# Nearest rows by maxima of 64 segments, norms in row strips of TensorE, and a table prepared in quarters

## The chip, the cores and the metric

The kernel runs on one core of a Trainium2 chip. Its time is the device time of one execution in microseconds. The engines are TensorE (PE in the profile), VectorE (DVE), ScalarE (ACT), GpSimd (POOL) and SyncE (SP), each with its own instruction stream; they order their work with semaphores. DMAs are issued from the streams of SP, ACT and POOL.

## The reference

`x` is 4096 x 128 and `adj` 4096 x 4096, both fp32. Four graph layers follow each other, each added to its input and normalized by rows. Only the first touches the change:

```python
def _lap_mul(A, x):
    d = 1.0 / jnp.sqrt(jnp.sum(A, axis=-1))
    return d[:, None] * (A @ (d[:, None] * x))
z = leaky_relu(_lap_mul(A, x) @ W1 + b1, 0.1)
sq = jnp.sum(z * z, axis=-1)
d2 = jnp.maximum(sq[:, None] + sq[None, :] - 2.0 * (z @ z.T), 0.0)
S = jnp.exp(-jnp.sqrt(d2 + 1e-10) / 2.0)
S = jnp.where(ranks_of(-S) < 4, S, 0.0)     # the 4 nearest rows of each row
out = _lap_mul(S + A, x) @ W2 + b2
```

The second layer is a masked attention of 4 heads, the third two hops `silu((adj @ x) @ W + b)`, the fourth `adj @ (scale * (adj @ (x @ weight)))`.

## The kernel before

Rows are worked on in 32 blocks of 128 (`NB`) and 8 chunks of 512 (`NCH`). First `adj` is read, transposed on PE, split into two fp16 halves and stored as 32 tiles of 2 MB. A product with `adj` (`product(k)`) walks the 8 chunks; each takes four tiles (quarters q = 0 to 3) of 24 matmuls, and each quarter needs its part of the operand (`x_ready`) and its tile in one of the four 2 MB slots of `tiles`.

Between the first product (K_AGG1) and the second (K_AGG2) lies the search for the four nearest rows. For each block PE computes `z @ z.T - sq/2` into all eight PSUM banks (`keys`, L808 to L821): per bank three fp16 matmuls of the split operand and one bf16 matmul with K=3 that adds the norms in three parts, which lie on the partitions 0 to 2 of `sq3`. ScalarE copies the block in four groups of 1024 columns into `key_rows` (L1100), two buffers in the slots 2 and 3 of `tiles`. VectorE takes the eight largest of 4096 keys with `max` (L1455, MAX8) and their places with `max_index` (L1460, MATCH_VALUE_LOAD and FIND_INDEX8). After the last block, `keep_places`, the distances, their roots and exponentials (L1477 to L1483 on VectorE, L1113 to L1118 on ScalarE), the degrees and the scaling of x (`scale_x`, L1249, with the fp16 split at L1241 and L1242) follow each other; ScalarE then stores the scaled x as a table in DRAM (`gtab`, L1120).

GpSimd waits for that table and gathers, block by block, the four near rows of each row by indirect DMA (L620), with a copy of the block's indices ahead (L615). VectorE weighs and adds them (`sum_near`, L1405 and L1407) and counts `u_ready`; PE adds four blocks' sums to a chunk's result (`add_near`, L758) after the third quarter of the next chunk, and applies the weights (`weigh`, L740). SP issues the tile loads of the product (L455): the tiles 0 and 1 of chunk 0 when the first product is over, the tiles 2 and 3 when the search is over, and then each when its slot has been used.

## Time and profile before

| | us |
|---|---|
| median of 3 runs (3095.28 to 3101.1) | 3098.47 |
| the profiled execution | 3102.47 |
| its span, first to last instruction | 3100.7 |
| PE / VectorE / ScalarE / GpSimd busy | 2762.3 / 1896.8 / 1025.2 / 883.1 |
| mean granted clock of PE, of full speed | 0.952 |

The page divides the span into 40 slices of 77.5 us. The search lies in slices 8 to 11, where VectorE is at 9 of 10 and no DMA moves. Busy time of PE is that of overlapping matmuls, so a PE that is always busy need not be at its peak; the starts of matmuls in the timeline tell its pace. "issue" stands for time in which an engine waited for nothing that the profile shows.

### The profile page before, as it was taken

To read this page: it belongs to the slowest core of one execution; us is meant where nothing else is said; L and a number is where in the kernel's file an instruction comes from. 1 tells how busy PE (TensorE), PEld (TensorE's weight loads), DVE (VectorE), ACT (ScalarE), POOL (GpSimd) and SP (SyncE) were. 2 spreads that over 40 slices of the span, in tenths; PEclk is the share of its full clock that TensorE was granted. 3 is DMA by queue.
4 is the path that set the end of the run, shared out by engine and by line. 5 is a ranking of instruction groups with operands and counts; after the bars stand their busy time and mean duration, and the time that the engine had idled before them with its cause. 6 is when DMAs were issued, how large, how long until landed. Compare 5 with 4: busy or idle time off the path is not lost.

```text
span 3100.7 us, 42461 instructions
## 1 busy us (share of the span) xinstructions
PE 2762.3 (89%) x15717; PEld 1352.3 (44%) x15717; DVE 1896.8 (61%) x3808; ACT 1025.2 (33%) x1207; POOL 883.1 (28%) x1234
## 2 busy tenths in 40 slices
PE   4567897999689687999999999999999999999998
PEld 4455443222134342444545444444454444444444
DVE  7898726899934558768686868686842324430022
ACT  3344301444300064454545454545466011110000
POOL 2000000000047500566656566656576000000000
PEclk7688998999889899999999999999999999999999
DMA  9899993000089520211111111111211897979797
GB/s 347 329 389 386 373 394 154 0 0 0 27 339 406 230 112 38 75 56 71 65 55 66 55 65 55 66 69 52 86 59 66 329 390 301 389 308 386 304 402 295
DMA packets 69222, 588.37 MB, mean 190 GB/s; under 512 B 7456, under 2 KB 15648, under 8 KB 38992
## 3 DMA queue, kind: packets, MB, share of 16 engines
q1 hardware_dynamic: 51200, 505.43, 41.5%
q10 hardware_dynamic: 12944, 71.31, 6.1%
q0 software_dynamic: 4928, 9.61, 1.0%
q8 instruction: 96, 1.57, 0.2%
q14 instruction: 54, 0.44, 0.0%
HBM read 509.78 MB, written 76.55 MB: 189 GB/s over the span
## 4 chain that ended last, share of the span: by engine, by line
PE 57%; DVE 15%; issue 12%; DMA 9%; POOL 5%; ACT 2%; DVEq 0%; POOLq 0%; ACTq 0%
PE PS L671 9%; PE PS L672 8%; PE PS L673 8%; DVE near L1520 7%; PE PS L960 6%; DMA adjT_tiles<-tiles 5%; PE PS L873 5%; PE PS L938 5%; PE PS L942 4%; POOL adj_rows L620 3%; PE PS L974 3%; DMA adj_rows<-in_adj_dram 2%; PE PS L664 2%; PE PS L855 2%; DVE tiles L1511 2%
## 5 line engine op out<-in xcount | busy, mean ns | idle before, releaser
L1520 DVE CUSTOM_DVE_ANT_0 near<-PS,tiles 128x512 bf16<-128x512 f32 x1024 | 670.1, 687 | 194.9 <-PE PS L873 191.9
L643 POOL TENSOR_TENSOR work<-work 128x256 f32<-128x256 f32 x512 | 364.7, 749 | 388.3 <-PE PS L960 364.2
L643 POOL TENSOR_TENSOR maskb<-maskb 128x256 f32<-128x256 f32 x504 | 366.5, 764 | 204.9 <-PE PS L960 191.3
L873 PE MATMUL PS<-R,qst 128*128 128x512 f16 x1024 | 355.7, 388 | 73.0 <-DVE rs_part L1520 67.3
L671 PE MATMUL PS<-tiles,XA 128*128 128x512 f16 x976 | 376.1, 385 | 36.7 <-issue 26.4
L938 PE MATMUL PS<-qst,R 128*128 128x256 f16 x2048 | 397.0, 276 | 2.8 <-ACT work L1168 1.6
L942 PE MATMUL PS<-identb,tiles 128*128 128x256 bf16 x2048 | 396.6, 276 | 0.0
L1168 ACT ACTIVATE work<-PS,zero 128x1024 f32<-128x1024 f32 x256 | 279.4, 1114 | 290.7 <-PE PS L942 289.9
L672 PE MATMUL PS<-tiles,XA 128*128 128x512 f16 x976 | 375.2, 384 | 0.0
L673 PE MATMUL PS<-tiles,XA 128*128 128x512 f16 x976 | 374.2, 383 | 0.0
L1168 ACT ACTIVATE maskb<-PS,zero 128x1024 f32<-128x1024 f32 x256 | 279.4, 1114 | 274.2 <-PE PS L942 272.9
L664 PE MATMUL PS<-ident,tiles 128*128 128x128 f32 x1024 | 176.6, 339 | 126.9 <-DVE tiles L1228 106.1
L938 PEld LDWEIGHTS PS<-qst,R 128*128 128x128 f16 x2048 | 196.0, 99 | 135.3 <-ACT work L1168 32.5
L615 POOL COPY idx_st<-near 128x4 uint32 (+1 forms) x32 | 7.5, 234 | 835.2 <-DMA scaled_x_rows<-R 835.0
L873 PEld LDWEIGHTS PS<-R,qst 128*128 128x128 f16 x1024 | 92.1, 97 | 335.2 <-DVE rs_part L1520 265.0
L664 PEld LDWEIGHTS PS<-ident,tiles 128*128 128x128 f32 x1024 | 152.1, 177 | 150.8 <-DVE tiles L1228 127.7
L942 PEld LDWEIGHTS PS<-identb,tiles 128*128 128x128 bf16 x2048 | 202.6, 99 | 25.4
L1031 ACT ACTIVATE tiles<-PS 128x512 f16<-128x512 f32 x256 | 142.2, 600 | 176.9 <-DMA adjT_tiles<-tiles 94.2
L1063 ACT ACTIVATE work<-PS 128x512 f32<-128x512 f32 x48 | 28.6, 596 | 516.4 <-PE PS L673 458.9
L1228 DVE SCALAR_TENSOR_TENSOR tiles<-PS,tiles 128x512 f16<-128x512 f32 x256 | 163.4, 685 | 33.3 <-ACT tiles L1031 31.8
L1100 ACT ACTIVATE tiles<-PS 128x1024 f32<-128x1024 f32 x128 | 123.1, 1027 | 176.3 <-DVE idx L1460 138.0
L671 PE MATMUL PS<-tiles,maskb 128*128 128x512 f16 x464 | 175.9, 379 | 0.0
(228 smaller groups left out, 3739.3 us busy)
## 6 DMA issues: line engine op xcount, KB each, us to landing
tiles<-adjT_tiles SPq DMA_DIRECT2D x168, 2048.0 KB, 9.9
tiles<-in_adj_dram SPq DMA_DIRECT2D x32, 2048.0 KB, 10.4
adjT_tiles<-tiles ACTq DMA_DIRECT2D x32, 2048.0 KB, 7.5
adj_rows<-in_adj_dram SPq DMA_DIRECT2D x30, 2048.0 KB, 7.7
maskb<-in_adj_dram SPq DMA_DIRECT2D x2, 2048.0 KB, 11.1
R<-adjT_tiles SPq DMA_DIRECT2D x2, 2048.0 KB, 10.7
query_chunks<-work SPq DMA_DIRECT2D x6, 512.0 KB, 2.6
qst<-query_chunks SPq DMA_DIRECT2D x6, 512.0 KB, 3.3
```

What stands on the lines that cost most here:

```text
L643: pool.tensor_tensor(even[:, pr, part], even[:, pr, part], odd[:, pr, part], ALU.add).then_inc(paired, 1)
L664: ins = pe.transpose(bank(c % TURN)[:, b * P:(b + 1) * P], src, ident[:, :])
L671: pe.matmul(y, x_hi, t_hi, start=start, stop=False, skip_group_check=True)
L672: pe.matmul(y, x_hi, t_lo, start=False, stop=False, skip_group_check=True)
L673: return pe.matmul(y, x_lo, t_hi, start=False, stop=stop, skip_group_check=True)
L873: pe.matmul(ring_slot("score", c, qb, h, t), qst[:, q % 2, h, qb * P:(qb + 1) * P], kst[:, h, t * CH:(t + 1) * CH], start=True, stop=True) ...
L938: pe.matmul(dst[:, i * 2 * P:(i + 1) * 2 * P], kst[:, h, kb * P:(kb + 1) * P], qst[:, c % 2, h, half * 2 * P:(half + 1) * 2 * P], start=(i ...
L942: ins = pe.matmul(dst.rearrange("p (h b q) -> p b h q", h=2, b=2)[:, i, :, :], masks[:, c % 2, 2 * half + i, kb * P:(kb + 1) * P], identb[ ...
L960: ins = pe.matmul(head_rows(6, h), V[:, kb * F + C * h:kb * F + C * (h + 1)], weights_of(g, h), start=(kb == 0), stop=(kb == NB - 1), skip ...
L1168: act.activation(expo[g % 4][:, pr, :], PS[:, (2 + 2 * pr) * CH:(4 + 2 * pr) * CH], ACT.Exp, bias=zero1[:, :], scale=ATT_SCALE / SPLIT ** ...
L1228: dve.scalar_tensor_tensor(tiles16[:, 2 + q % 2, 1, c, :], bank(c % 4), SPLIT, tiles16[:, 2 + q % 2, 0, c, :], ALU.mult, ALU.subtract)\
L1520: dve.tensor_tensor_reduce(out=junk[:, n % 2, :], in0=bank(n % 2), in1=mask_of(b)[:, t * CH:(t + 1) * CH], scale=1.0, scalar=-3.0e38, op0= ...
```

## The change

Each block's 4096 keys are seen as 64 segments of 64. VectorE takes the maximum of each segment with one reduce, the eight largest of the 64 maxima and their places, and sorts the four best segments by place (`list_segments`). SP stores every block of keys in DRAM (`store_key_row`, four buffers), GpSimd fetches the four segments of each row back by indirect DMA (`fetch_segments`), and VectorE searches the 256 candidates two blocks later (`search`, `LAG`). `key_rows` takes all four slots of `tiles`, so all four tiles of chunk 0 are loaded when their slots come free at the end of the search.

The norms `sq3` are made on all 128 partitions and `ones3` has 128; PE adds the norms of four banks first, with K=3 matmuls in four row strips (`tile_position`), then the three products of each bank. It waits for copies by half a block.

The work between search and table is done in four quarters of 8 blocks: three of them within the search loop, the last behind it. The loops of SP, ACT, DVE and POOL over blocks are written out. GpSimd gathers with the indices where they lie, without the copy. The diff, cut to its core (removed lines that the functions above show are left out):

```diff
@@ -33,6 +33,12 @@
+KROWS = 4
+SEG = 64
+NSEG = N // SEG
+LAG = 2
+BPQ = NB // TQ
+CPQ = NCH // TQ
...
@@ -206,20 +213,31 @@
...
-        sq3 = maskb[0:JD, 0, :]
...
+        sq3 = maskb[:, 0, :]
+        ones3 = sb("ones3", [P, P], bf16)
+        sel3 = sb("sel3", [P, JD])
...
+        cand = work[:, 0:KROWS * K_NEAR * SEG].rearrange("p (s n c) -> p s n c", s=KROWS, n=K_NEAR)
+        segmax = work[:, 2 * CH:2 * CH + 2 * NSEG].rearrange("p (s g) -> p s g", s=2)
...
+        seg_row = work[:, 3 * CH + 16:3 * CH + 16 + KROWS * 8].bitcast(u32).rearrange("p (s n) -> p s n", s=KROWS)
...
+        row_base = sb("row_base", [P, 1])
...
+        key_rows = [tiles[:, i, :] for i in range(KROWS)]
...
@@ -498,10 +518,18 @@
+            def store_key_row(b):
+                s = b % KROWS
+                sp.wait_ge(keys_copied, (b + 1) * NG)
+                if b >= KROWS:
+                    sp.wait_ge(cand_in[s], 16 * K_NEAR * (b // KROWS))
+                sp.dma_start(krow_d[s].rearrange("(p g) c -> p (g c)", g=NSEG), key_rows[s]).then_inc(krows_out[s], 16)
+            for b in range(NB):
+                store_key_row(b)
             for q in range(TQ):
-                slot_free(K_AGG2, 0, q)
-                if q >= 2:
-                    sp.wait_ge(near_found, NB)
+                sp.wait_ge(krows_out[q], 16 * (NB // KROWS))
+                sp.wait_ge(rows_listed, NB - KROWS + q + 1)
                 load_tile(0, q)
...
@@ -609,27 +638,37 @@
...
-                pool.tensor_copy(idx_st[:, s, :], near_idx[:, ds(b * K_NEAR, K_NEAR)])\
-                    .then_inc(idx_staged, 1)
-                pool.wait_ge(idx_staged, b + 1)
...
+            def fetch_segments(b):
+                s = b % KROWS
+                pool.wait_ge(rows_listed, b + 1)
+                pool.wait_ge(krows_out[s], 16 * (b // KROWS + 1))
+                if b >= KROWS:
+                    pool.wait_ge(near_found, b - KROWS + 1)
+                for n in range(K_NEAR):
+                    pool.indirect_dma_start(
+                        out=cand[:, s, n, :], out_offset=None, in_=krow_d[s][:, :],
+                        in_offset=bass.IndirectOffsetOnAxis(ap=seg_row[:, s, n:n + 1], axis=0),
+                    ).then_inc(cand_in[s], 16)
+            for b in range(NB):
+                fetch_segments(b)
+            pool.wait_ge(table_out, 16 * TQ)
+            def gather(b):
+                s = b % BPC
+                if b >= BPC:
+                    pool.wait_ge(u_ready, b - BPC + 1)
                 for n in range(K_NEAR):
                     pool.indirect_dma_start(
                         out=gat[:, s, n, :], out_offset=None, in_=gtab[:, :],
...
+                        in_offset=bass.IndirectOffsetOnAxis(
+                            ap=near_idx[:, b * K_NEAR + n:b * K_NEAR + n + 1], axis=0),
                     ).then_inc(rows_gathered[s], 16)
...
-                    pool.wait_ge(rows_gathered[s], i * (16 * K_NEAR))
...
+            for b in range(NB):
+                gather(b)
...
@@ -749,7 +788,7 @@
-                    pe.matmul(PS[0:JD, 6 * CH:7 * CH], neg_half[:, :], sqz[:, s, :], start=True,
+                    pe.matmul(bank(6), neg_half[:, :], sqz[:, s, :], start=True,
...
@@ -807,18 +846,21 @@
-                for g in range(NG):
+                for half in range(2):
                     if not first:
-                        pe.wait_ge(keys_copied, b * NG + (g + 1 - NG))
-                    for h in range(GRP // CH):
-                        o = g * GRP + h * CH
+                        pe.wait_ge(keys_copied, b * NG + (2 * half + 2 - NG))
+                    for r in range(4):
+                        o, strip = (4 * half + r) * CH, slice(C * r, C * r + JD)
+                        pe.matmul(PS[:, o:o + CH], ones3[strip, :], sq3[strip, o:o + CH], start=True, stop=False,
+                                  skip_group_check=True, tile_position=(C * r, 0))
+                    for r in range(4):
+                        o = (4 * half + r) * CH
                         hi, lo = (part[:, o:o + CH] for part in zT)
-                        pe.matmul(PS[:, o:o + CH], z_hi, hi, start=True, stop=False)
-                        pe.matmul(PS[:, o:o + CH], z_hi, lo, start=False, stop=False)
-                        pe.matmul(PS[:, o:o + CH], z_lo, hi, start=False, stop=False)
-                        ins = pe.matmul(PS[:, o:o + CH], ones3[:, :], sq3[:, o:o + CH], start=False,
-                                        stop=True)
-                    ins.then_inc(keys_ready, 1)
+                        pe.matmul(PS[:, o:o + CH], z_hi, hi, start=False, stop=False, skip_group_check=True)
+                        pe.matmul(PS[:, o:o + CH], z_hi, lo, start=False, stop=False, skip_group_check=True)
+                        ins = pe.matmul(PS[:, o:o + CH], z_lo, hi, start=False, stop=True, skip_group_check=True)
+                        if r % 2 == 1:
+                            ins.then_inc(keys_ready, 1)
...
@@ -1092,33 +1134,50 @@
+            def keys(b):
+                s = b % KROWS
+                if b >= KROWS:
+                    act.wait_ge(rows_listed, b - KROWS + 1)
+                    act.wait_ge(krows_out[s], 16 * (b // KROWS))
                 for g in range(NG):
                     act.wait_ge(keys_ready, b * NG + (g + 1))
                     act.activation(key_rows[s][:, g * GRP:(g + 1) * GRP], PS[:, g * GRP:(g + 1) * GRP],
                                    ACT.Copy).then_inc(keys_copied, 1)
+            def weights_near(q):
+                part = slice(q * BPQ * K_NEAR, (q + 1) * BPQ * K_NEAR)
+                act.wait_ge(d_near, q + 1)
+                act.activation(near_t[:, part], near_s[:, part], ACT.Sqrt, bias=zero1[:, :]).then_inc(s_near, 1)
+                act.wait_ge(s_near, 2 * q + 1)
+                act.activation(near_s[:, part], near_t[:, part], ACT.Exp, scale=-0.5, bias=zero1[:, :])\
+                    .then_inc(s_near, 1)
+            def root_near(q):
+                part = slice(q * BPQ, (q + 1) * BPQ)
+                act.wait_ge(deg2_ready, q + 1)
+                act.activation(deg[:, part], rdeg2[:, part], ACT.Sqrt, bias=zero1[:, :]).then_inc(deg2_root, 1)
+            def store_table(q):
+                part = slice(q * N // TQ, (q + 1) * N // TQ)
+                act.wait_ge(x_scaled, CPQ * (q + 1))
+                act.dma_start(gtab[part, :].rearrange("(b p) f -> p b f", p=P), by_block(scaled_x[:, part]))\
+                    .then_inc(table_out, 16)
             act.wait_ge(y_ready, NCH)
             act.wait_ge(y_copied, NCH)
...
+            for b in range(NB):
+                keys(b)
+                for q in range(TQ - 1):
+                    if b == BPQ * q + 12:
+                        weights_near(q)
+                    if b == BPQ * q + 14:
+                        root_near(q)
+                    if b == BPQ * q + 17:
+                        store_table(q)
+            store_table(TQ - 2)
+            weights_near(TQ - 1)
+            root_near(TQ - 1)
+            store_table(TQ - 1)
...
@@ -1278,6 +1319,10 @@
+            link(dve.tensor_reduce(sel3[:, :], ident[:, :].rearrange("p (r i) -> p i r", r=4)[:, 0:JD, :], X_AX, ALU.add))
+            link(dve.max(top8[:, 0, :], ident[:, :]))
+            link(dve.max_index(idx8[:, 0, :], top8[:, 0, :], ident[:, :]))
+            link(dve.tensor_scalar(row_base[:, :], idx8[:, 0, 0:1], float(NSEG), None, ALU.mult))
...
@@ -1445,45 +1490,88 @@
...
+            def list_segments(b):
+                s, r = b % 2, b % KROWS
+                dve.wait_ge(keys_copied, (b + 1) * NG)
+                link(dve.tensor_reduce(segmax[:, s, :], key_rows[r].rearrange("p (g c) -> p g c", c=SEG),
+                                       X_AX, ALU.max))
+                link(dve.max(top8[:, s, :], segmax[:, s, :]))
+                link(dve.max_index(idx8[:, s, :], top8[:, s, :], segmax[:, s, :]))
+                link(dve.tensor_scalar(seg_neg[:, s, 0:K_NEAR], idx8[:, s, 0:K_NEAR], -1.0, None, ALU.mult))
+                link(dve.max(seg_of[:, b, :], seg_neg[:, s, :]))
+                dve.tensor_scalar(seg_row[:, r, 0:K_NEAR], seg_of[:, b, 0:K_NEAR], -1.0, row_base[:, 0:1],
+                                  ALU.mult, ALU.add).then_inc(rows_listed, 1)
+            def search(b):
+                r = b % KROWS
+                dve.wait_ge(cand_in[r], 16 * K_NEAR * (b // KROWS + 1))
+                found = cand[:, r, :, :].rearrange("p n c -> p (n c)")
+                link(dve.max(key_of[:, b, :], found))
+                dve.max_index(pos_of[:, b, :], key_of[:, b, :], found).then_inc(near_found, 1)
+            def near_block(ap):
+                return ap.rearrange("p (b n) -> p b n", n=K_NEAR)
+            def place_near(q):
+                part = slice(q * BPQ, (q + 1) * BPQ)
+                pl, pt, sp_, st = (t[:, part, :] for t in (place, place_t, spot, seg_step))
+                seg = seg_of[:, part, :]
+                ns = near_block(near_s[:, :])[:, part, :]
+                dve.wait_ge(near_found, (q + 1) * BPQ)
+                mark(dve.scalar_tensor_tensor(ns, key_of[:, part, 0:K_NEAR], -2.0 / SPLIT ** 2,
+                                              over_features(sqn[:, part], BPQ, K_NEAR), ALU.mult, ALU.add))
+                mark(dve.tensor_copy(sp_, pos_of[:, part, 0:K_NEAR]))
+                mark(dve.tensor_tensor(st, seg[:, :, 0:JD], seg[:, :, 1:K_NEAR], ALU.subtract))
                 settle()
...
+                dve.tensor_scalar(ns, ns, 0.0, 1e-10, ALU.max, ALU.add).then_inc(d_near, 1)
+                mark(dve.tensor_scalar(st, st, float(SEG), -float(SEG), ALU.mult, ALU.add))
+                mark(dve.scalar_tensor_tensor(pl, seg[:, :, 0:1].to_broadcast([P, BPQ, K_NEAR]), -float(SEG), sp_,
+                                              ALU.mult, ALU.add))
+                settle()
+                for i in range(JD):
+                    link(dve.scalar_tensor_tensor(pt, sp_, float((i + 1) * SEG),
+                                                  st[:, :, i:i + 1].to_broadcast([P, BPQ, K_NEAR]),
+                                                  ALU.is_ge, ALU.mult))
+                    link(dve.tensor_tensor(pl, pl, pt, ALU.add))
+                link(dve.tensor_copy(near_block(near_idx[:, :])[:, part, :], pl))
+            def sum_near_weights(q):
+                part = slice(q * BPQ, (q + 1) * BPQ)
+                ns = near_block(near_s[:, :])[:, part, :]
+                dve.wait_ge(s_near, 2 * q + 2)
+                link(dve.tensor_reduce(rdeg2[:, part], ns, X_AX, ALU.add))
+                dve.tensor_tensor(rdeg2[:, part], rdeg2[:, part], rowsum[:, part], ALU.add).then_inc(deg2_ready, 1)
+                link(dve.tensor_scalar(ns, ns, SPLIT ** 2, None, ALU.mult))
+            def scale_near(q):
+                part = slice(q * BPQ, (q + 1) * BPQ)
+                dve.wait_ge(deg2_root, q + 1)
+                link(dve.reciprocal(rdeg2[:, part], deg[:, part]))
+                for j in range(q * CPQ, (q + 1) * CPQ):
+                    dve.tensor_tensor(by_block(scaled_x[:, j * CH:(j + 1) * CH]), by_block(xres[:, j * CH:(j + 1) * CH]),
+                                      over_features(rdeg2[:, j * BPC:(j + 1) * BPC]), ALU.mult).then_inc(x_scaled, 1)
+                dve.wait_ge(x_scaled, (q + 1) * CPQ)
+                for j in range(q * CPQ, (q + 1) * CPQ):
+                    split(K_AGG2, j, scaled_x[:, j * CH:(j + 1) * CH])
+            link(dve.memset(seg_neg[:, :, :], -1.0e9))
+            for b in range(NB):
+                list_segments(b)
+                if b >= LAG:
+                    search(b - LAG)
+                for q in range(TQ - 1):
+                    if b == BPQ * q + 9:
+                        place_near(q)
+                    if b == BPQ * q + 11:
+                        sum_near_weights(q)
+                    if b == BPQ * q + 13:
+                        scale_near(q)
+            for b in range(NB - LAG, NB):
+                search(b)
+            place_near(TQ - 1)
+            sum_near_weights(TQ - 1)
+            scale_near(TQ - 1)
             product(K_AGG2)
```

## Rows read from the trace of the kernel before

**Rows 1.** Search stretch: busy us (records) of PE, PEld, DVE, ACT, POOL; clock; DMA share; GB/s.
```profile
556.00:837.00 281.00, 264.12 (x984) 73.81 (x981) 276.48 (x154) 118.78 (x124) 0.00 (x0) 0.99 0.00 0
```

**Rows 2.** Groups of the search: count, busy us, mean ns, idle before them.
```profile
L1455 DVE MAX8 top<-tiles 128x8 f32<-128x4096 f32 x10 | 44.2, 4421 | 0.0
...
L1100 ACT ACTIVATE tiles<-PS 128x1024 f32<-128x1024 f32 x40 | 38.3, 1027 | 50.4 <-DVE idx L1460 47.0 <-PE PS L819 3.3
```

**Rows 3.** Timeline of the search: start us, duration us, engine, line.
```profile
554.79 4.43 DVE L1455 MAX8 top<-tiles 128x8 f32<-128x4096 f32 x1 [15.68 <-ACT tiles L1100]
...
618.48 4.42 DVE L1455 MAX8 top<-tiles 128x8 f32<-128x4096 f32 x1
...
620.92 0.39 PE L816 MATMUL PS<-R 128*128 128x512 f16 x1
...
621.67 0.38 PE L819 MATMUL PS<-maskb,ones 3*128 3x512 bf16 x1
...
621.99 0.39 PE L816 MATMUL PS<-R 128*128 128x512 f16 x1
```

**Rows 4.** Timeline of the tail; the last line is from the chain.
```profile
841.75 4.42 DVE L1460 FIND_INDEX8 idx<-top,tiles 128x8 uint32<-128x4096 f32 x1
...
849.14 0.29 DVE L1480 TENSOR_REDUCE rdeg<-near 128x32 f32<-128x128 f32 x1 [2.18 <-ACT near L1115]
...
852.43 0.69 DVE L1242 SCALAR_TENSOR_TENSOR XA<-R,XA 128x512 f16<-128x512 f32 x1
...
855.14 0.59 PE L671 MATMUL PS<-tiles,XA 128*128 128x512 f16 x1 [26.38 <-issue]
...
858.86 16.16 DMA scaled_x_rows<-R
```

**Rows 5.** Timeline of GpSimd's gathers, and of VectorE beside one of them.
```profile
880.98 0.20 POOL L615 COPY idx_st<-near 128x4 uint32<-128x4 uint32 x1
...
881.96 0.97 POOL L620 DMA_INDIRECT adj_rows<-scaled_x_rows,idx_st  x1 [0.79 <-POOL idx_st L615]
...
959.13 1.44 POOL L620 DMA_INDIRECT adj_rows<-scaled_x_rows,idx_st  x1 [0.30 <-issue]
...
960.12 0.49 DVE L1405 TENSOR_SCALAR adj_rows<-adj_rows,near 128x128 f32<-128x128 f32 x1 [0.38 <-DVE xres L1369]
```

**Rows 6.** GpSimd's gather line: ns min/median/max, first and last start, landing.
```profile
L620 POOL DMA_INDIRECT adj_rows<-scaled_x_rows,idx_st x128: 943/952/1448, 876.2 to 1064.5; - x128
...
DMA to landing us min/median/max: 2.5/6.4/8.0
```

**Rows 7.** Timeline of PE in the product behind the search.
```profile
905.45 2.08 PE L758 MATMUL PS<-ident,adj_rows 128*128 128x128 f32 x8 [11.86 <-DVE adj_rows L1407]
...
1053.09 0.38 PE L673 MATMUL PS<-tiles,XA 128*128 128x512 f16 x1
...
1053.30 1.05 PE L740 MATMUL PS<-w_sb,work 128*128 128x128 f32 x8
...
1069.03 2.08 PE L758 MATMUL PS<-ident,adj_rows 128*128 128x128 f32 x8 [14.67 <-DVE adj_rows L1407]
```

**Rows 8.** Groups of VectorE before the search, forms kept apart.
```profile
L1234 DVE TENSOR_REDUCE rs_part<-tiles 128x4096 f32 x24 | 105.9, 4413 | 1.8 <-DVE XA L1242 1.4 <-DVE fscale L1312 0.3
...
L1304 DVE SCALAR_TENSOR_TENSOR bq<-bq,keep 128x4 f32<-128x4 f32 x1 | 0.2, 164 | 0.0
```

**Rows 9.** Timeline of PE in the attention: one set of column strips.
```profile
1702.06 1.06 PE L960 MATMUL PS<-maskb,XA 128*32 128x512 f32 x8
```

**Rows 10.** A stretch of the product (columns of Rows 1), and the page's DMA issues.
```profile
970.00:1000.00 30.00, 29.08 (x141) 13.80 (x139) 12.68 (x31) 0.78 (x2) 21.49 (x26) 1.00 1.00 403
...
adjT_tiles<-tiles ACTq DMA_DIRECT2D x32, 2048.0 KB, 7.5
```

**Rows 11.** Two stretches of the attention's start (columns of Rows 1).
```profile
1150.00:1200.00 50.00, 39.70 (x137) 16.71 (x136) 36.66 (x111) 26.31 (x39) 0.00 (x0) 1.00 0.08 32
...
1200.00:1250.00 50.00, 36.95 (x117) 14.24 (x116) 39.39 (x126) 19.27 (x27) 0.00 (x0) 0.78 0.13 46
```

More of the change, by code:

```diff
@@ L148, in graph_layers_kernel @@
     adjT = nc.dram_tensor("adjT_tiles", (NCH * TQ * P, 2 * TC * CH), f16).ap()
+    krow_d = [nc.dram_tensor(f"key_segments{i}", (P * NSEG, SEG), f32).ap() for i in range(KROWS)]
     gtab = nc.dram_tensor("scaled_x_rows", (N, F), f32).ap()
@@ L332, in graph_layers_kernel @@
         keys_copied = sem("keys_copied")
+        rows_listed = sem("rows_listed")
+        krows_out = [sem(f"krows_out{i}") for i in range(KROWS)]
+        cand_in = [sem(f"cand_in{i}") for i in range(KROWS)]
         near_found = sem("near_found")
```

107 lines of the change are left out of this document (18 added, 89 removed).

## The prediction

> **What bounds the kernel now.** I read the page for the whole, then the windows and the groups of the search stage, then its timeline, and last the waits of the product behind it.
>
> The search runs from PE's first key matmul at 539.2 us to PE's first matmul of the next product at 855.1 us. In it VectorE is busy for 276.5 of 281 us and moves nothing by DMA [rows 1]. One block of 128 rows costs VectorE a MAX8 of 4.42 us and a FIND_INDEX8 of 4.42 [rows 2, 4]; the first MAX8 starts at 554.79 and the one seven blocks later at 618.48, 9.10 us a block [rows 3]. The 0.26 us left are a match load and two small copies; nothing is idle. PE is nearly as full: four matmuls to a bank take 1.07 us (816 at 620.92 to 816 at 621.99), so eight banks are 8.6 us [rows 3]. Removing VectorE's load alone could thus win only half a microsecond a block.
>
> Behind the last FIND_INDEX8 (begun 841.75, over at 846.17) a serial tail runs: PE starts at 855.1, the table is stored at 858.9, it lands 16.2 us later, and GpSimd's first gather starts at 876.2 [rows 4]. Then 128 gathers of 0.95 us with 0.30 between them run to 1064.5, and the first of each block waits 0.79 behind a copy of the indices of 0.20, 0.98 a block in all [rows 5, 6]. PE needs the first four blocks' sums at 893 and gets them at 905.45; it waits 14.67 us more for the last, to 1069.03 [rows 7]. So the stretch 539 to 1069 is one chain: search, tail, gathers.
>
> **VectorE in the search.** No row has a MAX8 over 64 or 256 elements. A TENSOR_REDUCE of 4096 takes 4.413 us [rows 8] and one of 128 takes 0.286 [rows 4]: 1.04 ns an element and 0.15 fixed, which MAX8's 4.42 fits. So 64 elements are 0.22 us and 256 are 0.42. The ends are the 0.15 of a copy of 4 elements and the 0.29 of the 128 elements for the first, 0.29 and 0.69 (a 512-element operation) for the second; I take the line through them.
> - Listing a block: the reduce over 4096 is 4.41, MAX8 0.22, match load and FIND_INDEX8 0.3, three small operations at 0.16 [rows 8], gaps between dependent operations 0.4: 5.8 us.
> - Searching 256 candidates: 0.42 + 0.5 + gaps 0.2 = 1.1 us.
> - A quarter's table work, three times inside the search: 14 small operations at 0.16 to 0.19 and their gaps, 2.8 us; three more, 0.6; reciprocal 0.2, two scalings of 0.69 and two splits of 1.15, the longer half of each again 0.69, with gaps [rows 4], 4.1: together 7.5 us.
> The list of block 31 ends after 32 x 5.8 + 30 x 1.1 + 3 x 7.5 = 241 us. That is an average of 7.6 us a block, against 9.1.
>
> **PE in the search.** In the product behind the search matmuls of this size follow each other at 0.215 us (L673 at 1053.09, the next at 1053.30) [rows 7], so three are 0.65; the K=3 one costs the other 0.42 of each 1.07, of which 0.32 lie between its start and the next [rows 3]. Now 24 matmuls are 5.2 us. Four norms side by side in row strips: in the attention four column strips in fp32 (eight records of 512 columns) take 1.06 us together [rows 9], 0.13 a record where a single fp16 matmul of as many columns has 0.215, so strips do overlap. I take 0.5 us for four with the change of shape on both sides (ends 0.32 and 4 x 0.32), twice a block: 6.2 us, at most 7.7. VectorE stays the bound, and even serial strips would cost almost nothing. PE comes to the first block after a pause and will run it at half pace as it does now: 24 x 0.43 + 2 = 12.3 us, so the last group is copied at about 552.6 and VectorE starts 2 us sooner than its 554.8 of now [rows 3].
>
> **The other queues.** ScalarE copies 4 x 1.03 us a block [rows 2] and at two blocks of a quarter waits for VectorE and loads function tables; four row buffers let it be three blocks ahead, so VectorE does not see it, and PE's short stalls there are covered by its 1.4 us a block of slack. SP stores 2 MB a block. The nearest row is the store of a tile, 7.5 us to landing, and at the 403 GB/s that the DMA engines carry 2 MB take 5.2 us [rows 10]: below 7.6. GpSimd issues four fetches: 4 x 1.25 = 5.0 us, below 7.6 [rows 5]. A list is ready at t, its last fetch issued at t + 4.0, landed 6.4 later (2.5 to 8.0) [rows 6]: t + 10.4, while the search for it comes after two more lists, at t + 14 or so. The cover is some 4 us; were it gone, the pace would be (latency + 6.9) / 3.
>
> **The tail.** 552.7 + 241 = 794 for the last list. Nothing hides the last fetch: 10.4 us more, then a search of 1.1: 805.5, where 846.2 stood. The chain through roots and exponentials keeps its length (8.9 us to the splits), because the two crossings to ScalarE and its table loads do not shrink with the columns: PE resumes its fourth quarter at 814.5. It has done the first three quarters of chunk 0 before that, since the slots of the tiles come free with lists 28 to 31 and x is ready for them. The last quarter of the table is stored after two scalings, at about 812; a quarter of 16.2 us is 4.1, the unloaded end of the landings 2.5, and I take 6: first gather 818.5, against 876.2.
>
> **The gathers and the product.** The copy goes: the indices are read where they lie. From the first gather to PE's first addition were 29.3 us (876.2 to 905.45), less three copies of 0.98: 26.4, so 845. PE itself reaches that point at 814.5 + 20.7 + 2 = 837 and stalls 8 us. From there to the end of its matmuls PE took 149 us (905.45 to 1054.35) [rows 7]; less small stalls of 2.4, 146.5: 991.5. GpSimd, 188.4 us between first and last gather, less 31 x 0.98: 158, and the 4.5 from there to PE: 981. DMA: 25 tiles of 2.1 MB (32 less the four of chunk 0 and three of chunk 1, loaded ahead) and 8.4 MB of gathers at 403 GB/s [rows 10], 151 us from 820: 971 and one quarter of 5.2. So GpSimd hands the bound to PE, and the chain that ended at 1069 ends at about 991.5: 77.5 us less.
>
> **Small additions.** Four VectorE operations at the start, where VectorE paces the transposes: +1.3. A larger fill on GpSimd and wider weights for the norm sums: +0.5 (0 to 1.5). The epilogue's operations on 128 partitions, not 3, have the same columns: nothing.
>
> Sum: the profiled execution took 3102.5 us (span 3100.7); 3102.5 - 77.5 + 1.8 = 3026.8. It lies 4.0 above the median of the runs: forecast 3023 us.
>
> **The rivals.**
> - *Gathers still bound* (10%). For: the waits name the gathers. If the copy's time comes back as a wait of GpSimd elsewhere, 5.9 us a block from 818.5 ends at 1011: 3043. Against: the copy and 0.78 behind it are plain in every block [rows 5].
> - *Fetches come late* (16%). A gather took up to 1.448 us [rows 6], and VectorE has a TENSOR_SCALAR of 0.49 us beside one that ran from 959.13 to 960.57 [rows 5]; the search now runs many such small operations, and stores of 2 MB queue beside the fetches. If the latency is 20 us the pace is (20 + 6.9) / 3 = 9.0 and the search keeps its length: the gain is the tail and the copies, 3023 + 45 = 3068. It decides above 16 us of latency. The Trainium skill (SBUF — State Buffer, SBUF: two separate sides) says that VectorE's two-port modes, which tensor_scalar can enter, lock GpSimd out of descriptor writing while tensor_reduce does not. By it only the small operations and splits would delay fetches, which the pair that overlaps in [rows 5] agrees with.
> - *PE's clock falls* (7%, the slower side). PE now idles about 1.4 us in every block. At the 1.2 GHz level a matmul's pitch is 0.43 and a block 24 x 0.43 + 2 = 12.3 us, PE then paces the search, and 32 of them end at 933, not 794: 3160. It turns slower than before when the pace passes 10 us, that is when PE has the low level for over half of the stage. For: with PE busy 37 of 50 us the granted clock was 0.78. Against: busy 39.7 of 50 it was 1.00, and 0.99 in the search now [rows 1, 11]; PE would be busy for 80%. The Trainium skill (TensorE: Matmul & The Clock Gate, A second HAM failure mode) describes such a fall where PE pauses shortly between groups of matmuls as it cycles through PSUM banks; no row of this search shows it.
> - *The strips run one after another* (5%): 7.7 us for PE, 3026. *Small operations are cheaper than my line* (part of the forecast): 0.4 us a block, 3010.
>
> **How the numbers follow.** The forecast holds with 62%, its own range 3003 to 3040; late fetches 16%, gathers 10%, strips 5%, clock 7%. The range to 3068 takes in the first three; below, 2998 allows for a search at 7.0 us a block. About 0.2% (6 us) is what a measurement can tell. All cases but the clock, and a small share of the late fetches, are faster: 90%; within 0.2% 3%; slower 7%.
>
> **What would show it.** Right: MAX8 on tiles gone, list blocks 7 to 8 us apart, PE's norm starts less than 0.1 us apart, no wait of VectorE for candidates before the last block, first gather of table rows near 818, gather pitch 1.25 with nothing between blocks, PE's last wait for sums small. Wrong: VectorE waiting for the fetches each block, a granted clock well below 1 in the search, or gathers longer than 1.0 us.

## The result, and the profile after

| | before | after |
|---|---|---|
| median of the runs timed together, us | 3097.12 (4 runs) | 3005.11 (3000.05 to 3008.17, 4 runs) |
| ratio | 1 | 0.970, 95% interval 0.9683 to 0.9717 |
| the profiled execution, us | 3102.47 | 3000.05 |
| its span, us | 3100.7 | 2998.2 |
| VectorE / GpSimd busy, us | 1896.8 / 883.1 | 1818.5 / 994.1 |

The change takes 92 us off; the forecast was 75. A second set of five runs of the changed kernel gave 3004.83 (ratio 0.9705, interval 0.9687 to 0.9723).

Kernels are compared below by one length, the **stage**: from TensorE's first matmul of the search (its wait for `maskb`) to the first `weigh` behind the last addition of near rows. Before it runs from 539.17 to 1075.31, 536.1 us; after from 534.94 to 975.17, 440.2 us (439.2 in the profile of the second set). That is 95.9 us: 70.8 up to the end of VectorE's work on the last block's keys (846.17, and 771.16 for the last list), 4.5 from there to the first gather, and 20.6 behind it. The start of the stage itself moved between 534 and 544 us in kernels whose work up to there is alike, so the stages here and in the experiments compare distances from the start and no absolute times.

The window of the search after (busy us and records of PE, PEld, DVE, ACT, POOL; clock; DMA share; GB/s), which answers [rows 1]:
```profile
545.00:750.00 205.00, 188.49 (x986) 73.90 (x984) 196.71 (x347) 133.19 (x140) 107.30 (x114) 0.98 0.87 341
```
VectorE is still the fullest, 96%, but the DMA engines, idle before, now carry 341 GB/s beside it.

The timeline of VectorE over one block after (start, duration), which answers [rows 3]:
```profile
596.09 4.40 DVE L1496 TENSOR_REDUCE work<-tiles 128x64 f32<-128x4096 f32 x1
600.52 0.23 DVE L1498 MAX8 top<-work 128x8 f32<-128x64 f32 x1
600.79 0.09 DVE L1499 MATCH_VALUE_LOAD idx<-top,work 128x8 f32 x1
600.86 0.22 DVE L1499 FIND_INDEX8 idx<-top,work 128x8 uint32<-128x64 f32 x1
601.12 0.17 DVE L1500 TENSOR_SCALAR work<-idx 128x4 f32<-128x4 uint32 x1
601.32 0.17 DVE L1501 MAX8 work<-work 128x8 f32<-128x8 f32 x1
601.53 0.23 DVE L1502 TENSOR_SCALAR work<-work,row_base 128x4 uint32<-128x4 f32 x1
601.67 0.42 DVE L1509 MAX8 work<-work 128x8 f32<-128x256 f32 x1
602.12 0.09 DVE L1510 MATCH_VALUE_LOAD work<-work 128x8 f32 x1
602.20 0.42 DVE L1510 FIND_INDEX8 work<-work 128x8 uint32<-128x256 f32 x1
602.54 4.40 DVE L1496 TENSOR_REDUCE work<-tiles 128x64 f32<-128x4096 f32 x1
```
From reduce to reduce 6.45 us, where MAX8 to MAX8 was 9.10: the list is 5.58 of it and the search of the candidates 0.87. Nothing waits.

The timeline of PE over one block after:
```profile
691.61 0.40 PE L854 MATMUL PS<-maskb,ones 3*128 3x512 bf16 x4
691.94 0.39 PE L859 MATMUL PS<-R 128*128 128x512 f16 x1
...
694.32 0.38 PE L861 MATMUL PS<-R 128*128 128x512 f16 x1
694.63 0.40 PE L854 MATMUL PS<-maskb,ones 3*128 3x512 bf16 x4
694.96 0.39 PE L859 MATMUL PS<-R 128*128 128x512 f16 x1
...
697.66 0.40 PE L854 MATMUL PS<-maskb,ones 3*128 3x512 bf16 x4
```
Four norm matmuls of 512 columns take 0.33 us to the next product (694.63 to 694.96), where one alone took 0.32 before ([rows 3]). With the step ahead of them a group of four costs 0.44 us: half of a block of 6.05 us less 24 products of 0.215. A block is 6.05 us (691.61 to 697.66), 0.4 below VectorE's.

The timeline from the last list to the first gather, all engines (it answers [rows 4]); the number in brackets is the idle time ahead, and what ended it:
```profile
763.52 0.59 PE L710 MATMUL PS<-tiles,XA 128*128 128x512 f16 x1 [20.58 <-DMA tiles<-adjT_tiles]
...
765.50 4.40 DVE L1496 TENSOR_REDUCE work<-tiles 128x64 f32<-128x4096 f32 x1
...
770.93 0.23 DVE L1502 TENSOR_SCALAR work<-work,row_base 128x4 uint32<-128x4 f32 x1
...
774.80 0.43 DVE L1509 MAX8 work<-work 128x8 f32<-128x256 f32 x1 [2.78 <-DMA work<-key_segments,work]
775.18 0.94 POOL L648 DMA_INDIRECT work<-key_segments,work  x1 [0.30 <-issue]
...
781.38 0.43 DVE L1509 MAX8 work<-work 128x8 f32<-128x256 f32 x1 [5.62 <-DMA work<-key_segments,work]
...
788.23 0.37 ACTq L1163 DMA_DIRECT2D scaled_x_rows<-R  x1
...
790.63 0.61 PE L710 MATMUL PS<-tiles,XA 128*128 128x512 f16 x1 [9.85 <-DVE XA L1301]
...
796.64 0.94 POOL L664 DMA_INDIRECT adj_rows<-scaled_x_rows,near  x1 [20.52 <-DMA scaled_x_rows<-R]
```
VectorE waits for fetched segments twice in all, behind its last two lists. The last segments come 10.2 us after their list (771.16 to 781.38). The last quarter of the table is stored at 788.23, lands 8.2 us later, and the first gather starts at 796.64.

The product behind it (PE's timeline, then GpSimd's gather line with its ns min/median/max, and a window), which answers [rows 6, 7, 10]:
```profile
824.78 2.07 PE L797 MATMUL PS<-ident,adj_rows 128*128 128x128 f32 x8 [11.61 <-DVE adj_rows L1452]
...
968.47 1.06 PE L797 MATMUL PS<-ident,adj_rows 128*128 128x128 f32 x8
...
L664 POOL DMA_INDIRECT adj_rows<-scaled_x_rows,near x128: 938/944/1442, 796.6 to 959.4; - x128
...
850.00:950.00 100.00, 100.00 (x500) 50.44 (x498) 50.35 (x121) 4.17 (x9) 76.31 (x78) 1.00 1.01 404
```
PE's wait of 14.67 us for the last sums is gone; PE is busy throughout, and so are the DMA engines, at 404 GB/s. The gathers take 162.8 us from first to last, 188.4 before.

### The profile page after: what moved, and what is told of

Read it like the earlier page. It is cut to its first block, busy times and chain, and to the rows that moved or that the text cites. A ratio compares the mean times of both kernels' runs of the same rounds, so it can differ in the third digit from the quotient of the medians.

```text
span 2998.2 us, 42339 instructions
## 1 busy us (share of the span) xinstructions
PE 2671.9 (89%) x15717; PEld 1352.5 (45%) x15717; DVE 1818.5 (61%) x4036; ACT 1038.6 (35%) x1222; POOL 994.1 (33%) x1331
## 3 DMA queue, kind: packets, MB, share of 16 engines
q1 hardware_dynamic: 55808, 572.54, 48.5%
## 4 chain that ended last, share of the span: by engine, by line
PE 62%; DVE 22%; DMA 9%; issue 3%; ACT 2%; POOL 2%; DVEq 0%; ACTq 0%
PE PS L710 10%; PE PS L711 10%; PE PS L712 10%; DVE near L1608 7%; PE PS L1002 6%; PE PS L915 5%; DMA adjT_tiles<-tiles 5%; PE PS L980 5%; PE PS L984 4%; DVE work L1496 4%; PE PS L1016 3%; DMA adj_rows<-in_adj_dram 3%; PE PS L703 2%; PE PS L897 2%; DVE tiles L1599 2%
## 5 line engine op out<-in xcount | busy, mean ns | idle before, releaser
L710 PE MATMUL PS<-tiles,XA 128*128 128x512 f16 x976 | 375.3, 384 | 41.1 <-DMA tiles<-adjT_tiles 26.4
L648 POOL DMA_INDIRECT work<-key_segments,work x128 | 121.0, 946 | 614.9 <-DMA key_segments<-tiles 518.0
L710 PE MATMUL PS<-tiles,maskb 128*128 128x512 f16 x464 | 175.9, 379 | 0.0
L711 PE MATMUL PS<-tiles,maskb 128*128 128x512 f16 x464 | 175.9, 379 | 0.0
```

The costliest lines, as they stand in the source:

```text
L710: pe.matmul(y, x_hi, t_hi, start=start, stop=False, skip_group_check=True)
L711: pe.matmul(y, x_hi, t_lo, start=False, stop=False, skip_group_check=True)
```

## The experiments

Stage lengths, each by its profile and cut in three for the kernels with segments: (a) first matmul to first reduce, (b) first to last reduce, (c) last reduce to first gather, (d) first gather to `weigh`.

| kernel | median us | ratio, 95% interval | stage | a | b | c | d |
|---|---|---|---|---|---|---|---|
| before | 3097.1 | | 536.1 | | | | |
| changed | 3005.1 | 0.9683 to 0.9717 | 440.2 | 10.3 | 220.3 | 31.1 | 178.5 |
| no row strips | 3090.2 | 0.9966 to 0.9996 | 521.1 | 15.6 | 268.8 | 62.8 | 174.0 |
| no strips, table in one piece | 3070.5 | 0.9896 to 0.9947 | 511.0 | 16.7 | 271.9 | 38.4 | 184.0 |
| table in one piece | 2991.3 | 0.9645 to 0.968 | 428.2 | 10.2 | 199.1 | 35.9 | 183.0 |
| no sort | 2998.4 | 0.9669 to 0.9704 | 433.0 | 10.3 | 210.4 | 34.3 | 178.1 |
| one piece, no sort | 2987.8 | 0.9634 to 0.967 | 420.6 | 10.2 | 189.3 | 37.5 | 183.6 |
| searched after one list, not two | 3034.6 | 0.9783 to 0.9832 | 470.4 | 10.2 | 250.9 | 30.9 | 178.4 |
| copy of indices put back | 3001.9 | 0.9683 to 0.9723 | 442.2 | 10.3 | 220.3 | 31.4 | 180.2 |
| before + strips | 3105.7 | 1.0002 to 1.0045 | 523.2 | | | | |
| before, no copy, written out | 3075.4 | 0.9915 to 0.9963 | 509.6 | | | | |
| before, copy kept, written out | 3081.5 | 0.9944 to 0.9971 | 513.8 | | | | |

The ratios are to the kernel before in the same set of runs; each row's stage is that of one profile.

**The changed kernel again**, as the base of the first set.

> The changed kernel as it is, as the level for the others of this call. It had 3005 us against 3097 before. If the 18 us below the forecast come from the search stage, its first list starts some 10 us after PE's first norm matmul, and lists follow every 6.45 us; if part of them was the luck of one profile (the search started 4.2 us earlier than before), the first norm matmul lies near 539 us again and the time near 3009.

3004.8: the same. The first matmul of the search lies at 534.1 us again, and the last three columns repeat within 0.4 us; the first is 8.8.

**No row strips.** The norms go back to being the fourth matmul of each bank.
```diff
-                for half in range(2):
+                for g in range(NG):
...
-                        pe.matmul(PS[:, o:o + CH], ones3[strip, :], sq3[strip, o:o + CH], start=True, stop=False,
-                                  skip_group_check=True, tile_position=(C * r, 0))
...
+                        ins = pe.matmul(PS[:, o:o + CH], ones3[0:JD, :], sq3[0:JD, o:o + CH], start=False,
+                                        stop=True)
```


> The changed kernel with the norms as the fourth matmul of each bank, as before, and copies waited for by group. Theory: the strips are what lets VectorE's saving show; without them PE needs 8 x 1.07 = 8.56 us a block and paces the search: the last list ends near 820 us, not 771, and the kernel takes about 3053 us. Rival: PE's time hides behind VectorE's anyway (as it did in the kernel before): 3005 to 3010 us.

3090.2: 85 us lost, nearly the whole gain, and 37 more than expected. A window in the middle, then the store of the table: its four issues, who waited, and the time to landing.
```profile
600.00:800.00 200.00, 200.00 (x750) 56.24 (x748) 161.07 (x293) 103.35 (x107) 89.94 (x95) 1.00 0.69 268
...
850.00:860.00 10.00, 10.00 (x48) 4.55 (x47) 1.18 (x3) 0.00 (x0) 0.00 (x0) 1.00 1.01 428
...
L1160 ACTq DMA_DIRECT2D scaled_x_rows<-R x4: 366/372/406, 701.4 to 848.9; - x4
...
  POOL adj_rows L664: 52.2, 1
...
DMA to landing us min/median/max: 3.3/3.3/39.4
```
PE is never idle and VectorE only 81% busy: PE paces the search at 8.67 us a block, quarters included, and that is 48.5 of the 85 (column b). Column c has 31.7 more, which the expectation had no term for: the last quarter of the table, 512 KB issued at 848.9, took 39.4 us to land where the last quarter took 8.2 in the changed kernel. Columns a and d change by 5.3 and -4.5. PE was in the product already and kept freeing slots, and the tile loads filled the DMA engines at 428 GB/s beside it.

**No strips, the table in one piece**, to tell whether the loads beside it held the store.
```diff
+PQ = 1
-BPQ = NB // TQ
+BPQ = NB // PQ
-            store_table(TQ - 2)
-            weights_near(TQ - 1)
+            weights_near(PQ - 1)
```
(and the same with every TQ of the table work.)

> The changed kernel without row strips (the norms as the fourth 128 x 512 matmul of every bank) and with the table's work in one piece behind the search. Without strips alone the time was 3090.2, 85 us above the changed kernel: 48.5 of it between the first and the last reduce (TensorE's 8.56 us a block), and 31.7 between the last reduce and the first gather, where the last quarter of the table took 39.4 us to land, with the DMA engines at 424 GB/s on the tiles that TensorE, already at the product, kept freeing. Theory: in one piece TensorE cannot start the product before the table's data exist, so no tile loads lie beside the store, it lands in about 9 us, and the last reduce stands 36 us ahead of the first gather; minus 27 there, minus 3 in the loop, plus 9 behind the first gather (TensorE starts the product later): 3069, within 6 us. Rival: the store is slow whatever lies beside it, or the quarters hide more than that in the long loop: 3090 or more.

3070.5, as expected. Four times the bytes landed in 8.7 us, and column c fell from 62.8 to 38.4: so it is not the size that sets the store's time, and what moved beside it does, as the theory says (no tile load was issued between 832.5 and 863.7 us here). The no-sort kernel below has the slow store too: its third quarter landed 40.2 us behind its issue, at 406 GB/s. The whole stage is only 10.1 us shorter than without strips alone, since b and d grew by 3.1 and 10.0; 5.4 of the difference in time between the two profiled executions, 15.0, lie ahead of the stage.

**The table in one piece**, the same edit in the changed kernel.

> The changed kernel with the table's work in one piece behind the search, not in quarters. Theory: the quarters only move VectorE's work, since VectorE paces the search. Without them the search is 3 x 6.8 = 20 us shorter; behind it come roots (4.5), 8 scalings (5.8) and a table of 2 MB that lands after 16.2 us: the first gather starts near 790 us against 796.6, and the kernel takes about 2998 us, at most 3005. Rival: the quarters hide work that would lie bare (16.2 against 8.2 us for the store, and three quarters of chunk 0 on PE, 15.5 us): then 3016 us or more.

2991.3: 13.5 us faster than the changed kernel, where 7 were expected with a store of 16.2 us; it landed in 8.7. The quarters cost 21.1 us in column b, since VectorE paces the loop, and give back 4.8 in c and 4.5 in d (three quarters of chunk 0 are then multiplied before the table is stored): 11.8 lost.

**No sort** of the four segments before the fetch:
```diff
-                link(dve.tensor_scalar(seg_neg[:, s, 0:K_NEAR], idx8[:, s, 0:K_NEAR], -1.0, None, ALU.mult))
-                link(dve.max(seg_of[:, b, :], seg_neg[:, s, :]))
...
```


> The changed kernel whose four segments are fetched in the order of their maxima: the sort by place (one MAX8 of 8 and one small operation a block) goes, one conversion a quarter comes. Exactly equal keys in different segments could be told apart otherwise. Theory: VectorE paces the search at 6.45 us, PE would at 6.05; 0.4 us a block goes, 12 us in all, 2993 us, and both engines are then full. Rival: the pace is that of the ring of buffers or of the stores: no change, 3005 us.

2998.4: 6.5 us faster, where 12 were expected. Column b is 9.9 shorter, 0.32 us a block, and outside the quarters the reduces lie 6.04 us apart, which is TensorE's pace; 3.2 of it are lost in c, where the table's store landed later.

**Both.**

> The changed kernel with both edits at once that each shortened it: the table's work in one piece behind the search (alone 2991.3 against 3004.8) and the segments taken in the order in which they are found, with no sort (alone 2998.4). Measured from the first row-strip matmul to the end of the stage, the one took 11.4 us out and the other 6.7. Theory: the loop is paced by VectorE (6.42 us a block without the quarters), the sort's two operations are 0.31 us of that, and TensorE's own 6.05 us a block is the floor just below; so the gains add: 3005 - 13.5 - 6.5 = 2985, within 3 us, and the reduces lie 6.1 us apart. Rival: without the quarters the loop already meets TensorE's 6.05 or ScalarE's copies, and the sort's removal buys nothing more: 2991.

2987.8, the fastest kernel of the study: 107 us below before in the same set (3094.7). The stage is 7.6 us shorter than with one piece alone, and reduces lie 189.3 / 31 = 6.11 us apart, 0.06 above PE's block; most are 6.04, the last is 7.35, with a wait of 1.21 for fetched segments. The timed intervals of the two overlap, so the last step is shown by the traces and not by the times. At 6.04 VectorE and PE are level again; that further cuts on VectorE alone would buy nothing follows from this, and was not tried.

**Searched after one list, not two** (`LAG = 1` for 2).

> The changed kernel with a block's candidates searched one list after its own instead of two. Theory: a block's four segments are there 10.2 us behind its list (as at the last block, 771.16 to 781.38), so two blocks take 10.2 + 5.58 + 0.87 = 16.65 us, 8.3 a block instead of 6.45; 31 of them make 58 us, of which the three quarters of table work fill about 11: 47 us slower, 3052, between 3045 and 3065, with VectorE waiting some 3.5 us for the fetched segments before nearly every search. Rival: inside the loop the fetches land within one block's 6.45 us and only the last ones are slow: 3005 to 3010.

3034.6: 30 us slower, in column b alone (30.6), 28.2 of which are 18 waits of VectorE for fetched segments. The 47 was too much. VectorE's line beside GpSimd's issues:
```profile
604.88 0.95 POOL L648 DMA_INDIRECT work<-key_segments,work  x1 [6.11 <-DVE work L1502]
...
608.63 0.95 POOL L648 DMA_INDIRECT work<-key_segments,work  x1 [0.30 <-issue]
...
612.36 0.43 DVE L1509 MAX8 work<-work 128x8 f32<-128x256 f32 x1 [1.31 <-DMA work<-key_segments,work]
```
The list was ready at 604.61 and its segments at 612.36: 7.75 us. Over the 18 blocks before the last reduce at which VectorE waited it was 6.9 to 12.9 us, so the 10.2 taken from the last block lies within that spread and is too long for most blocks. In the changed kernel most searches come 12.8 us behind their list, and none waits inside the loop; against 12.9 that cover is thin.

**Strips alone**, in the kernel before, with the half-block waits and the norms on all partitions that belong to them.

> The kernel before with one part of the change alone: the four norm matmuls of a half run in row strips, ahead of the products; the list of keys stays as it was. Theory: before, VectorE paces the search at 9.10 us a block with its own list and TensorE's 8.56 us lies under it, so TensorE at 6.05 us only waits longer: no change, 3096, within 4 us. Rival: TensorE's 8.56 us and the low clock at the search's start share in that pace, since a wait for a half of the banks can fall on either side: 10 to 25 us faster, 3072 to 3087.

No gain: ratio 1.0002 to 1.0045. The median, 3105.7, lies 10 us above the 3096 of "no change" (within 4) and only the lower group of runs below comes near the rival's 3087. VectorE's 9.1 us a block hides what PE saves: 282.3 us from the first MAX8 to the last, here and before. The granted clock fell, though (window of this kernel; [rows 1] has 0.99):
```profile
700.00:750.00 50.00, 41.23 (x185) 15.02 (x183) 49.12 (x29) 19.77 (x21) 0.00 (x0) 0.86 0.00 0
```
PE, with gaps of a third of each block, had the lower of its two levels (1.2 of 2.4 GHz) for part of the search. The runs form two groups, 3 from 3084.5 to 3089.2 and 7 from 3103.9 to 3111.4; the trace is of the first. Its stage is 13 us shorter than before's: the first MAX8 comes 5.6 us sooner behind the start, and the first gather 6.5 sooner behind the table's store, which landed in 9.3 us and not in 16.2. Over a whole execution the granted clock was 0.944 to 0.949 in the first group and 0.939 to 0.944 in the second. Where the second group loses its time no trace shows; it stays open.

**The copy of the indices put back** into the changed kernel:
```diff
+                pool.tensor_copy(idx_st[:, s, :], near_idx[:, b * K_NEAR:(b + 1) * K_NEAR]).then_inc(idx_staged, 1)
+                pool.wait_ge(idx_staged, b + 1)
...
```


> The changed kernel with the copy of the row numbers by GpSimd before every four gathers put back. Theory: the gathers take 189.3 us again in place of 163.7 and end at 986; TensorE, which now ends its adds at 968.5 with no wait at the end, waits for the last of them until about 990: 20 us slower, 3025, within 5 us. Rival: TensorE's adds and the DMA rate (404 GB/s) are the bound and the copies lie beside them: 3005.

3001.9: no change, where 3025 was expected. GpSimd's timeline in this kernel:
```profile
905.26 0.94 POOL L668 DMA_INDIRECT adj_rows<-scaled_x_rows,idx_st  x1 [0.30 <-issue]
906.21 0.19 POOL L665 COPY idx_st<-near 128x4 uint32<-128x4 uint32 x1
906.67 0.96 POOL L668 DMA_INDIRECT adj_rows<-scaled_x_rows,idx_st  x1 [0.27 <-POOL idx_st L665]
```
The copy is the same 0.19 us, but the gather follows it after 0.27, not 0.79 [rows 5]. All copies together make the gathers 6.5 us longer (169.4 for 162.8 from first to last), and 4.5 of that is hidden: from the last gather to the last addition are 4.5 us where PE waits for it ([rows 6, 7]: 1064.5 to 1069.03), and 9.0 in the changed kernel (959.4 to 968.47). What is left is the 2.0 us of the stage.

**The gathers of the kernel before without the copy**, written out for all blocks.
```diff
-                pool.tensor_copy(idx_st[:, s, :], near_idx[:, ds(b * K_NEAR, K_NEAR)])\
-                    .then_inc(idx_staged, 1)
-                pool.wait_ge(idx_staged, b + 1)
-                apart(pool)
...
-            with pool.Fori(1, NCH) as i:
+            for b in range(NB):
+                gather(b)
```


> The kernel before with another part alone: the gathers take their row numbers where they lie, with no copy of them by GpSimd before every four. Theory: before, GpSimd's 128 gathers took 189.3 us (876.15 to 1065.5) and set the end of the stage; without the copies they take the 163.7 us that they took in the changed kernel, 25.6 less, so TensorE's 143.7 us from its first add become the bound: first add 28 us behind the first gather, 904.3, last at 1048, against 1069: 21 us faster, 3076, within 5 us. Rival: the gathers' data, not their issue, sets the pace, so the copies cost nothing: 3097.

3075.4, 19 us faster, as expected. From the first gather to `weigh` it is 179.0 us, 199.2 before.

**The same with the copy kept**: only `apart(pool)` (a semaphore increment between the copy's wait and the gather) and the loop go.

> The kernel before, its gathers written out for all 32 blocks in place of a loop, with the copy of the row numbers kept, but without the semaphore increment that stood between the copy's wait and the first gather. It undoes the reading that the copy was the cost: with the copy put back into the changed kernel the gathers came 5.34 us apart by fours, without it 5.00, and before 5.77, and the time did not move (3001.9 against 3004.8). Theory: of the 25.6 us that the gathers took longer before, the copy is 32 x 0.34 = 11 at most and the increment and its gap of 0.79 us in place of 0.27 are 32 x 0.5 = 16; with that gone GpSimd ends near 1050 and TensorE's 143.7 us from its first add (905) is the bound at 1049: as fast as without any copy, 3075 to 3080. Rival: the copy is what counts and the loop form costs nothing: 3092 or more.

3081.5, a little above the 3075 to 3080 expected: 14 us of the 19, though the intervals of the two ratios overlap. From first to last gather: 188.4 us before, 170.6 here, 164.0 without the copy. So the increment and the loop cost 17.8 us of GpSimd and the copy 6.6. The trace of before tells the two apart: its first four blocks are gathered ahead of the loop, with the increment, and blocks 1 to 3 of them have the same gap (block 1 in [rows 5]: 0.79) as the blocks within the loop (0.78 to 0.79). A gather behind its copy within the loop of before, and the like in this kernel:
```profile
975.65 0.97 POOL L620 DMA_INDIRECT adj_rows<-scaled_x_rows,idx_st  x1 [0.78 <-POOL idx_st L615]
...
874.70 0.96 POOL L619 DMA_INDIRECT adj_rows<-scaled_x_rows,idx_st  x1 [0.27 <-POOL idx_st L615]
```
In 32 blocks the difference is 16 us, so nearly all of the 17.8 is the increment. From the first gather to `weigh` this kernel takes 181.3 us; the column "stage" shows a larger gain for both, since the table's store landed in 9.4 us here and in 13.2 without the copy, against 16.2 before.

## Why the forecast came out as it did

The time, 3005, lies in the range of 2998 to 3068, 18 us below the 3023 and near the range's low end. The sign was right, and so was the mechanism in the main: the chain of search, tail and gathers shortens, the gathers hand the bound to PE, and PE's adds end the stage. On the profiles' own scale the sum gave 3026.8 and 3000.05 came; the end of the adds was put at 991.5 and lies at 968.5, which is 23.0 of the 26.8. The other 3.7 are the small additions (1.8), which the start's own spread would hide, and 1.9 behind the stage's last addition. Against the medians 18 us are left, since the profiled execution is 5.1 us below the median of the changed kernel, and 4.0 had been taken off. The 23 are made of:

- **The start of the search**, 539.2 with 1.3 to 1.8 us added, was 534.9: 4.3. The start varies by 10 us from kernel to kernel, which the forecast had no row for; it is 534.9 and 534.1 in the two profiles of the changed kernel, and whether that is luck is open.
- **The first list**, 13.5 us behind it; measured 10.3: 3.2. I let PE run the whole first block at half pace. Full pace came 6.3 us after the start, where it took 13 before, when PE's fourth matmul of each bank was still there (lines below). The lower level lasted for less time behind a like pause: 3.1 to 6.3 us in the eight profiles of kernels with strips, 7.6 to 30.6 in the five without. Why is not shown.
- **VectorE's loop**, 241 us; measured 225.9 from the first reduce to the end of the last list: 15.1. It is a matter of size in three terms: the list 5.58 for 5.8 (32 x 0.22 = 7.0), the search 0.87 for 1.1 (30 x 0.23 = 6.9), and each quarter 7.0 for 7.5 (1.5). Of the rivals' list it is "small operations are cheaper than my line" (3010) that came. The line for durations held to 0.01 us (MAX8 of 64 elements 0.23, of 256 0.42; reduce 4.40). The gaps did not: the seven durations of a list add up to 5.51 us and the list is 5.58, so the gaps I put at 0.4 are 0.07, and those of the search, 0.2, are nothing.
- **The last fetch**, 10.4: 10.2. **PE's return**, 8.9 behind the search: 8.4.
- **The table's landing**, 6 us: 8.2, and the first gather 14.4 behind the search instead of 13: 1.4 the other way. **The first addition**, 26.4 behind the first gather: 28.1, 1.7 the other way; the last rows of the first four blocks landed 7.9 us behind their issue.
- **PE from first to last addition**, 146.5: 143.7, 2.8.

Together 4.3 + 3.2 + 15.1 + 0.4 - 1.4 - 1.7 + 2.8 = 22.7.

The lines of PE's timeline between which full pace came, two of after and two of before (a matmul of 512 columns lasts 0.6 us at the lower level and 0.38 at the higher):
```profile
540.72 0.61 PE L854 MATMUL PS<-maskb,ones 3*128 3x512 bf16 x4
...
541.55 0.38 PE L860 MATMUL PS<-R 128*128 128x512 f16 x1
...
551.55 0.63 PE L818 MATMUL PS<-R 128*128 128x512 f16 x1
552.12 0.39 PE L819 MATMUL PS<-maskb,ones 3*128 3x512 bf16 x1
```

Two statements fell. That the copy cost GpSimd 0.98 us a block was a misreading of [rows 5]. About that much went (25.6 us from first to last gather for 30.4; most blocks 5.00 apart, some up to 5.9), but the gap of 0.79 came with the increment behind the copy: increment and loop were 17.8 of the 24.4 us that went with the copy in the kernel before, and a copy without them cost the changed kernel nothing. And the quarters were costed (7.5 us each; 7.0 measured) without the question whether they pay: they lose 12 us net.

"Even serial strips would cost almost nothing" was given with 7.7 us for PE. That was for strips one after another and wasn't tried. It leaned on 7.6 us a block for VectorE; measured it is 220.3 / 31 = 7.1 with the quarters and 6.45 without, so PE at 7.7 would have set the pace, some 19 us slower (an estimate: 31 x 0.6). At 8.6 us, without strips, PE does take over and the time is 3090.

The rivals: gathers still bound (3043): no, PE waits once, for the first sums. Fetches late (3068): no, VectorE waits 8.4 us in all, behind the last two lists. The cover of some 4 us was less, though: the search comes 12.8 us behind its list, not 14, and fetches took up to 12.9 where the run with one list shows them. The row of the fetches is
```profile
L648 POOL DMA_INDIRECT work<-key_segments,work x128: 938/944/1024, 552.3 to 775.2; - x128
```
and no issue was held for more than 0.08 us. The Trainium skill (SBUF — State Buffer, SBUF: two separate sides) has it that the pair of ports which VectorE shares with GpSimd is locked by a VectorE operation in a two-port mode, or by one with two SBUF inputs against a GpSimd operation that reads SBUF. The trace agrees in so far as the 104 issues that ran beside a reduce, which has one input, took 0.94 us on average, and the other 24 took 0.95. PE's clock falls (3160): it did not, 0.98 from 545 to 750 us with PE at 92%; it did fall to 0.86 in the kernel before with strips alone, so such a fall can come here. Strips one after another (3026): no, four in 0.33 us. The Trainium skill (TensorEngine Tiling (Array Packing), Key Properties) says that different tiles can run their matmuls at the same time, and the trace agrees: four took 0.33 us, one 0.32.

**Where the 92 us come from**, then: the whole change but the strips is worth 7 us with quarters (3090.2 for 3097.3 in its set) and 25 with the table in one piece (3070.5 for 3095.5 in its set). These two hold the gathers' new form, which alone is worth 14 to 19 in the kernel before, so little of them is left for the new list. Strips alone are worth nothing; all parts together 92. The quarters take 13.5 away. The new list with strips but with the old gathers was not run.

## What to carry to other kernels

When two engines are within half a microsecond of each other in a loop (9.10 and 8.56 us here), neither cut shows much alone; cost each part against the other engine's floor, and make both or none. Work moved into a loop is free only on an engine that does not pace it: the quarters went to VectorE, which did, and doing them in one piece behind the loop was 13.5 us faster. Before a wait is put down to the operation named in it, look at what else stands between the two instructions: the increment beside it cost GpSimd some 16 us here, the copy that the row named 6.6.

## What the runs showed of the hardware that was not expected

- A quarter of the table, 512 KB, landed in 3.3 to 18.4 us in the changed kernel (8.2 for the last) and in 39.4 and 40.2 us when tile loads kept the DMA engines at 404 and 406 GB/s beside it (mean over 849 to 888 us without strips, 752 to 792 without the sort); all 2 MB landed in 8.7 us with the tile loads held back. From this, not from a run: a small transfer on which an engine waits is best issued before the slots of large loads come free.
- A semaphore increment between the wait for GpSimd's copy and its indirect DMA went with a hand-over of 0.79 us, ahead of the loop and within it; without increment and loop it was 0.27.
- Four K=3 matmuls of 512 columns in row strips took 0.33 us from the first to the next product, and one alone 0.32; counted from the product ahead, 0.44 and 0.42.
- TensorE's granted clock in the search was 0.98 in the changed kernel and 0.86 to 0.90 in the kernel before with strips alone, where PE pauses for 3 us of every block (550 to 800 us).
